# Audio tower on eight cores: unused matmuls taken out, small loads ahead of the frames, late projections in plain fp32

**Profile.** One profiled execution on the slowest core, in us unless ns is written; L12 is line 12 of the kernel. 1 busy time (PEld: TensorE's weight loads), 2 busy tenths in 40 slices (PEclk: granted clock), 3 DMA queues, 4 the chain that ended last, 5 costly groups with the idle time before them and its releaser, 6 DMA issues.

```text
span 101.4 us, 2048 instructions; the slowest of 8 cores (98.7 to 101.4 us)
## 1 busy us (share of the span) xinstructions
PE 91.1 (90%) x744; PEld 63.0 (62%) x744; DVE 66.2 (65%) x151; ACT 55.9 (55%) x101; POOL 40.7 (40%) x53
## 2 busy tenths in 40 slices
PE   5970898999999999599999999999999999998960
PEld 1300257578866556327899997787465677676950
DVE  0000915999498999973957692899898866836230
ACT  0501328953996970164798785999899420714000
POOL 7400000795086904561088540606419752470000
PEclk9999999999999999966999999999999999999999
DMA  1799997597984999993986000486600000002131
GB/s 17 207 238 313 345 266 229 165 359 178 311 244 87 272 225 216 165 228 99 355 235 228 6 0 0 119 294 203 227 0 6 0 0 0 3 0 49 58 143 54
DMA packets 13082, 15.58 MB, mean 154 GB/s; under 512 B 955, under 2 KB 10913, under 8 KB 13072
## 3 DMA queue, kind: packets, MB, share of 16 engines
q1 hardware_dynamic: 12254, 13.63, 48.5%
q10 hardware_dynamic: 818, 1.82, 6.2%
HBM read 14.69 MB, written 0.75 MB: 152 GB/s over the span
## 4 chain that ended last, share of the span: by engine, by line
PE 69%; DVE 10%; DMA 8%; issue 4%; ACT 3%; POOL 1%; SPq 0%; POOLq 0%; DVEq 0%
DMA columns<-in_columns 8%; PE unit_bank L624 8%; PE s_bank L381 8%; PE acc_pair L381 8%; PE acc L381 6%; PE s_bank L384 4%; PE acc_pair L432 4%; PE acc_pair L384 4%; PE turn_o_bank L381 3%; PE s_bank L538 3%; PE acc L384 3%; DVE gate_terms L1306 2%; ACT acts L738 2%; PE s_bank L428 2%; PE turn_o_bank L418 2%
## 5 line engine op out<-in xcount | busy, mean ns | idle before, releaser
L381 PE MATMUL acc_pair<-weights,acts 128*128 128x512 f32 (+2 forms) x48 | 14.7, 406 | 0.3 <-issue 0.3
L983 POOL TENSOR_TENSOR weights<-w_stage,weights 128x512 fp32r<-128x512 f32 x4 | 6.0, 1512 | 18.9 <-ACT weights L742 18.9
L381 PEld LDWEIGHTS acc_pair<-weights,acts 128*128 128x128 f32 (+2 forms) x48 | 8.4, 184 | 4.7 <-issue 2.7
L381 PE MATMUL acc<-weights,acts 128*127 128x512 f32 (+2 forms) x32 | 9.3, 401 | 0.0
L428 PE MATMUL s_bank<-h,ones 1*128 1x512 f32 x6 | 5.8, 1105 | 3.7 <-ACT rows_all L839 3.7
L384 PE MATMUL acc_pair<-weights,acts 128*128 128x512 f32 (+2 forms) x24 | 8.5, 393 | 0.0
L1004 POOL TENSOR_TENSOR qkv<-qkv,cos_all 128x506 f32<-128x506 f32 (+2 forms) x4 | 5.9, 1471 | 5.7 <-DVE swapped L1199 5.7
L776 ACT ACTIVATE unit_stage<-unit_stage 128x1024 f32<-128x1024 f32 x8 | 7.9, 1052 | 0.0
L994 POOL TENSOR_TENSOR wqkv_lo<-wqkv_stage,wqkv_hi 128x1024 fp32r<-128x1024 f32 x3 | 7.2, 2409 | 0.9 <-ACT wqkv_hi L770 0.9
L381 PEld LDWEIGHTS acc<-weights,acts 128*127 128x127 f32 (+2 forms) x32 | 5.3, 185 | 2.3 <-issue 1.6
L1145 DVE TENSOR_TENSOR acts<-columns,acts 128x16 fp32r<-128x16 f32 x1 | 0.2, 177 | 10.0 <-ACT acts L859 10.0
(11 more groups left out here) (189 smaller groups left out, 232.0 us busy)
## 6 DMA issues: line engine op xcount, KB each, us to landing
unit_stage<-in_ffn_units SPq DMA_DIRECT2D x4, 1024.0 KB, 8.7
w_stage<-in_ffn_units SPq DMA_DIRECT2D x2, 1024.0 KB, 7.6
row_stage<-in_ffn_units SPq DMA_DIRECT2D x2, 1024.0 KB, 10.3
wqkv_stage<-in_Wqkv SPq DMA_DIRECT2D x3, 512.0 KB, 16.7
w_stage<-in_W ACTq DMA_DIRECT2D x2, 512.0 KB, 14.2
w_stage<-in_Wo SPq DMA_DIRECT2D x4, 256.0 KB, 10.1
row_stage<-in_x_rows SPq DMA_DIRECT2D x1, 512.0 KB, 9.9
w_stage<-in_W SPq DMA_DIRECT2D x1, 512.0 KB, 13.8
```

Source lines behind the costliest of these rows:

```text
L381: nc.tensor.matmul(bank, lhs, rhs, start=first and n == 0, stop=False)
L983: nc.gpsimd.tensor_tensor(w_lo[:, k, :], w_raw[:, k, :], w_hi[:, k, :].bitcast(F32), ALU.subtract).then_inc(w_lo_s[True], 1)
```

**Timings so far.**

| what | value |
|---|---|
| three runs | 102.73, 102.85, 103.76 us |
| the profiled execution's own time | 103.18 us |
| span of its slowest core (4) | 101.4 us |
| spans of the eight cores | 98.7 to 101.4 us |
| granted TensorE clock, core 4 and the highest | 0.983 and 1.000 |
| busy: TensorE, VectorE, ScalarE, GpSimd | 91.1, 66.2, 55.9, 40.7 us |
| mean DMA rate | 154 GB/s |

**Task.**

```python
def tok(x, W, b, g1, b1, g2, b2):                 # 375 frames x 64 -> 23 tokens of 1024 -> 512
    x = x[:, :23 * 16, :].reshape(bsz, 23, 1024)
    x = layer_norm(x, g1, b1, 1e-6)
    return layer_norm(x @ W + b, g2, b2, 1e-6)

def attn(x, Wq, bq, Wk, bk, Wv, bv, Wo, bo):      # 16 heads in 4 groups, 32 wide, T = 23
    Q, K, V = rope(x @ Wq + bq), rope(x @ Wk + bk), x @ Wv + bv
    W = softmax(where(causal, Q @ K.T * 32 ** -0.5, min))
    return (W @ V) @ Wo + bo

def ffn(h, pweight, nweight, exps, bexps, mask_weight, scale, pbias, nbias, biasscale):
    soft = sigmoid(pweight) - sigmoid(nweight)    # 512 x 512 x 4 bits
    weight = einsum('oin,n->oi', soft, exps * sigmoid(mask_weight)) * scale[0]
    bias = bit_ste(einsum('on,n->o', pbias - nbias, bexps), 4) * biasscale[0]
    return einsum('bsi,oi->bso', h, weight) + bias

h = tok(x, ...)
h = h + attn(layernorm(h), ...)
h = h + ffn(layernorm(h), ...)
```

**Patch.** It does five things.

1. The three `keep_warm` calls (an fp32 product of ones, 512 columns wide, that nobody reads) are gone. The bias product of the FFN and the third row's product take places among the turns.
2. The columns are loaded first, then the row vectors, then the gates, all ahead of the frames. The gates come as one row (14 numbers) instead of being broadcast by the DMA to 128 partitions; a product with ones spreads them, and ScalarE copies them out.
3. VectorE makes the FFN's bias and the gate sums before it looks at the frames; before, the first stood in the middle of the x products and the second behind the last late x split.
4. All six blocks are projected in two parts. The late part of each is four plain fp32 products on the raw weights, from an unsplit copy of the turned h, instead of twelve fp32r products. Rope has five pieces instead of four.
5. The order of many instructions on all engines is another: the fold of y's last tile now stands behind the turns of h, and the units' products and tanhs have moved.

```diff
-ROPES = [(0, 2, EARLY_PART), (2, 4, EARLY_PART), (4, 5, WHOLE), (0, 4, LATE_PART)]
+ROPES = [(0, 2, True), (2, 4, True), (4, 5, True), (0, 4, False), (4, 5, False)]
...
+        hT_late = sb("hT_late", [P, KH, LATE_TOK])
...
+        gate_line = f_bias[0:1, 0:GATES]
...
             def load_gates():
-                sp.dma_start(gates[:], gates_in.partition_broadcast(P)).then_inc(gates_here, 16)
+                sp.dma_start(gate_line, gates_in.unsqueeze(0)).then_inc(gates_here, 16)
...
+            load_columns()
             load_row_vectors()
-            load_columns()
+            load_gates()
             load_frames(1)
...
+            def spread_gates():
+                pe.wait_ge(ones_set, 1)
+                pe.wait_ge(gates_here, 16)
+                nc.tensor.matmul(o_bank[:, 0:GATES], ones[0:1, :], gate_line, start=True, stop=True).then_inc(gates_acc, 1)
...
             def project_late(n):
 
-                bank, cols = b_bank(n), slice(n * P, (n + 1) * P)
                 pe.wait_ge(h_gained, n // B_BANK + 1)
-                pe.wait_ge(hT_hi_s, NT)
-                pe.wait_ge(wqkv_lo_s, n // 2 + 1)
+                pe.wait_ge(wqkv_here[n // 2], 16)
+                pe.wait_ge(hT_late_s, 1)
                 for k in range(KH):
-                    high_products(bank, wqkv_hi[:, k, cols], (hT_hi[:, k, 0:LATE_COLS],), k == 0)
-                    high_products(bank, wqkv_lo[:, k, cols], (hT_hi[:, k, 0:LATE_COLS],))
-                pe.wait_ge(hT_lo_s, NT)
-                for k in range(KH):
-                    mm = low_product(bank, wqkv_hi[:, k, cols], hT_lo[:, k, 0:LATE_COLS], k == KH - 1)
+                    mm = nc.tensor.matmul(b_bank(n), wqkv_raw[n // 2][:, k, n % 2 * P:(n % 2 + 1) * P], hT_late[:, k, :],
+                                          start=(k == 0), stop=(k == KH - 1))
                 mm.then_inc(b_acc, 1)
...
             warm_up()
+            spread_gates()
             spread_rows(0, 2)
-            spread_rows(2, 3)
-            keep_warm()
             x_turn(0)
             x_turn(1)
             x_turn(2)
+            spread_f_bias()
+            spread_rows(2, 3)
             x_turn(3)
-            keep_warm()
-            keep_warm()
             x_product(0, 0)
+            x_product(0, 1)
             x_product(1, 0)
             x_product(1, 1)
-            x_product(0, 1)
             fold_turn(0)
...
             project(3)
             project(4)
+            h_turn(2)
+            unit_product(2)
             project_late(0)
             project_late(1)
             project_late(2)
             project_late(3)
-            unit_product(2)
-            scores(0)
-            scores(1)
+            project_late(4)
+            project_late(5)
             unit_product(3)
             project(5)
-            scores(2)
+            scores(0)
...
+            def h_late():
+                act.wait_ge(h_turned, NT)
+                nc.scalar.activation(hT_late[:], turned(h_bank[2], LATE_TOK), ACT.Copy).then_inc(hT_late_s, 1)
...
+            def gates_out():
+                act.wait_ge(gates_acc, 1)
+                nc.scalar.activation(gates[:], o_bank[:, 0:GATES], ACT.Copy).then_inc(gates_spread, 1)
...
             extra_low()
+            ffn_bias()
+            gates_of_bits()
             x_statistics(0, 0)
             x_statistics(0, 1)
+            aggregate("x", 0)
+            x_low(0)
             x_statistics(1, 0)
+            w_low(0)
...
-            gates_of_bits()
             add_fold()
```

More of the change, by code:

```diff
@@ L78 @@
 A_BANKS, B_BANK = 3, 2
-EARLY_PART, LATE_PART, WHOLE = range(3)
-PARTED = 4
-ROPES = [(0, 2, EARLY_PART), (2, 4, EARLY_PART), (4, 5, WHOLE), (0, 4, LATE_PART)]
+ROPES = [(0, 2, True), (2, 4, True), (4, 5, True), (0, 4, False), (4, 5, False)]
 A_ROPES = 3
@@ L261, in rope_swap_of @@
         def rope_swap_of(i):
-            at, end, _ = ROPES[i]
-            n = rope_count(i)
+            at, end, early = ROPES[i]
+            n = A_TOK if early else LATE_TOK
             return swapped[:, i % 2, 0:(end - at) * n].rearrange("p (b t) -> p b t", t=n)
         def over_blocks(t, i):
-            at, end, _ = ROPES[i]
-            return t[:, rope_tokens(i)].unsqueeze(1).broadcast_to([P, end - at, rope_count(i)])
+            at, end, early = ROPES[i]
+            return t[:, rope_tokens(i)].unsqueeze(1).broadcast_to([P, end - at, A_TOK if early else LATE_TOK])
         def a_bank(n):
-            return early_bank[n % A_BANKS][:, 0:A_COLS if n < PARTED else TOK]
+            return early_bank[n % A_BANKS][:, 0:A_COLS]
         def b_bank(n):
-            return late_bank[n // B_BANK][:, n % B_BANK * P:n % B_BANK * P + LATE_COLS]
+            return late_bank[n // B_BANK][:, n % B_BANK * LATE_TOK:(n % B_BANK + 1) * LATE_TOK]
         def a_part(j):
             t, m = TILES[j]
-            return slice(t, t + m)
+            return slice(t - LATE_TOK, t - LATE_TOK + m)
         def heads_of(t, c):
@@ L410, in x_turn @@
                     pe.wait_ge(x_lo_s[0], X_PAIR * (n - X_BANKS + 1))
+                elif n == 1:
+                    pe.wait_ge(gates_spread, 1)
                 bank, pairs = x_bank[n % X_BANKS], KX // X_PAIR
@@ L473, in project @@
                 bank, cols = a_bank(n), slice(n * P, (n + 1) * P)
[L474 to L475 removed]
+                pe.wait_ge(hT_hi_s, 2)
                 pe.wait_ge(wqkv_hi_s, n // 2 + 1)
@@ L508, in v_turn @@
                 if r == 0:
-                    pe.wait_ge(hT_lo_s, NT)
+                    pe.wait_ge(hT_late_s, 1)
                 else:
-                    pe.wait_ge(b_out, B_BANK)
+                    pe.wait_ge(b_out, BLOCKS)
                 pe.wait_ge(zeroed, ZEROED_SLOTS)
@@ L556, in values @@
                 elif c == 1:
-                    pe.wait_ge(b_out, PARTED)
+                    pe.wait_ge(b_out, BLOCKS)
                 else:
@@ L652, in _ @@
             x_turn(5)
+            x_product(0, 2)
             x_product(0, 3)
-            x_product(1, 3)
-            x_product(1, 4)
             x_product(0, 4)
             x_product(0, 5)
-            spread_f_bias()
+            x_product(1, 3)
             x_product(0, 6)
             x_product(0, 7)
+            x_product(1, 4)
             x_product(1, 5)
+            y_fold(0)
             x_product(1, 6)
-            y_fold(0)
             x_product(1, 7)
@@ L666, in _ @@
             y_fold(1)
+            fold_turn(1)
             x_product(2, 1)
@@ L672, in _ @@
             x_product(2, 6)
-            fold_turn(1)
             x_product(2, 7)
-            y_fold(2)
             unit_product(0)
+            unit_product(1)
             h_turn(0)
             h_turn(1)
-            unit_product(1)
+            y_fold(2)
             project(0)
@@ L689, in _ @@
             project_late(3)
-            unit_product(2)
-            scores(0)
-            scores(1)
+            project_late(4)
+            project_late(5)
             unit_product(3)
             project(5)
-            scores(2)
+            scores(0)
             v_turn(0)
             v_turn(1)
+            scores(1)
+            unit_product(4)
+            unit_product(5)
+            scores(2)
             scores(3)
-            unit_product(4)
             values(0)
+            unit_product(6)
             values(1)
-            unit_product(5)
+            unit_product(7)
             wo_tile(0)
@@ L706, in _ @@
             wo_tile(1)
+            f_turn(0)
             wo_tile(2)
-            f_turn(0)
-            unit_product(6)
-            unit_product(7)
+            f_turn(1)
             f_tile(0)
-            f_turn(1)
             f_turn(2)
@@ L796, in evacuate @@
                 act.wait_ge(qkv_bias_here, 16)
[L797 to L800, removed]
+                dst, src = qkv[:, n, LATE_TOK:TOK] if n < ROPED else vT[:, EARLY:, 0:SEQ], a_bank(n)[:, 0:A_TOK]
                 if n == V_BLOCK:
@@ L807, in evacuate_late @@
                 act.wait_ge(b_acc, (n // B_BANK + 1) * B_BANK)
-                nc.scalar.activation(qkv[:, n, 0:LATE_TOK], b_bank(n)[:, 0:LATE_TOK], ACT.Identity, bias=qkv_bias[:, n:n + 1]).then_inc(b_out, 1)
+                dst, src = qkv[:, n, 0:LATE_TOK] if n < ROPED else vT[:, 0:EARLY, 0:SEQ], b_bank(n)
+                if n == V_BLOCK:
+                    src = src.rearrange("p (s q) -> p s q", q=SEQ)
+                nc.scalar.activation(dst, src, ACT.Identity, bias=qkv_bias[:, n:n + 1]).then_inc(b_out, 1)
             def spread_keys(early):
@@ L869, in _ @@
             extra_high()
+            gates_out()
+            gate_tanhs()
             rows_out(0)
             rows_out(1)
-            rows_out(2)
             x_high(0)
@@ L875, in _ @@
             x_high(2)
+            x_high(3)
             w_high(0)
-            x_high(3)
             w_high(1)
@@ L880, in _ @@
             x_high(5)
+            rows_out(2)
             x_high(6)
@@ L885, in _ @@
             w_high(4)
+            fold_out(0)
```

(109 more changed lines are left out.)

35 lines of the change are left out of this document (12 added, 23 removed).

**Forecast.** TensorE's own work, behind a head waiting for small loads, was taken to bound the kernel: 102.85 us less 2.7 (head), 1.5 (gate work) and 1 (projections) gave about 97.7 us, range 95.2 to 101.0 us.

**Effect.** New time over old: 0.9575, so faster.

| what | before | after |
|---|---|---|
| device time, median (all runs of this measurement) | 103.31 us | 99.51 us |
| ratio of the time after to the time before, 95% interval | | 0.9575 (0.9446 to 0.9704) |
| the profiled execution's own time | 103.18 us | 98.58 us |
| span of the slowest core in it | 101.4 us | 96.8 us |
| median span of its eight cores | 99.35 us | 94.35 us |

What follows compares the result with a forecast made beforehand.

Steps and rivals of the forecast that it cites:

- the first term: The head, up to the first x product: 2.7 us gained in the sum.
- the second: VectorE's gate work leaving the chain that ends in the second fold turn: 1.5 us in the sum.
- The head: Start to first x product: turns start near 10.7 us instead of 14.6, first product at about 17 us, 2.7 us gained.
- The middle of the x phase: At the fold turn at 41.57 us, TensorE's 1.0 us wait goes: 1 us, perhaps 1 more where the clock drops.
- The projections: Six late blocks take 4.6 us instead of 5.4 for four, blocks 4 and 5 fall; 2.2 us less, 1 us counted.
- The feared slow case: Gates' row lands late, VectorE's 7 us go first, first product at 22 us, kernel 104.5 us; slower by over 1%: 0.06.

Runs made afterwards that it cites:

- the second set: The unchanged kernel before, measured again beside the second set of experiments: 82 cores at full clock, median span 99.10 us (99.65 us with the first set).

**Why the prediction was right, and where a step failed.**

The kernel was forecast at 97.7 us (95.2 to 101.0), faster with a chance of 0.87, and took 99.5 us, or 0.9575 of the time before. The direction was right and so was the place of the gain, TensorE's own work and its head. Of the three terms of the sum, one was too large by more than half, one was too small, and the third had the right size for a wrong reason. That the sum comes so near is in part luck: 1.5 us too much in the first term and 1.2 us too little in the second nearly cancel.

**The main cause of the gain, in the median core, is that the three unused 512-column fp32 products no longer stand on TensorE ahead of the x products.** Taken out of the kernel before, alone, they bring the median span of the cores at full clock (a mean granted clock of at least 0.99) from 99.65 to 97.00 us; put back into the changed kernel, they bring it from 94.55 to 97.10 us. That is about 2.6 us of a difference of 5.1 us. For the device time, which the slowest core sets, this cause is not shown at that size: with the products put back the changed kernel took 99.74 us in the median of four runs and 99.51 us without them, and 99.34 us against 98.58 us at the least. Between the slowest cores of the two profiled runs the largest part of the 4.6 us, 3.35 us, lies between the first x product and the first projection (29.41 to 26.06 us).

**The head was put at 2.7 us and gave 1.2 us.** The step was that the turns can start near 10.7 us and the first x product at 17 us, against 19.74 us before. Two things were wrong in it. The 19.74 us were those of the slowest core, read from its chain (19.18 us in its timeline), where the median core had 18.61 us in the timeline; in the changed kernel the cores start it between 16.8 and 18.8 us, 17.40 us in the median. On the slowest core the head gave only 0.35 us. And the forecast put the gates' row on the slow side only, landing as late as the columns had. It lands well before that and still costs: its product stands on TensorE right behind the warm-up product, waits for a load that takes 5.73 us to land (TensorE is idle for 2.46 us of it), and holds back two row products that had run at 3.1 to 6.9 us in idle time. They now take 3.61 us, from 8.10 to 11.70 us, right ahead of the first turn. In the kernel before with the small loads, the gate work and GpSimd's fold roots moved ahead, the unused products left in, the first x product came 1.27 us later. In the run with a second warm-up product in the idle time the same two row products took 1.97 us, so 3.61 us is close to half speed. The Trainium skill, in "TensorE: Matmul & The Clock Gate", section "What's actually happening", has the clock gate at half rate by default until the engine has been busy for a while; the two durations agree with it.

**The middle of the x phase was put at 1 us, or 2 on a core whose clock drops in it, and counted as 1.5; it gave 2.7 us.** The wait at the second fold turn did come from VectorE's gate work: with only GpSimd's order mended the same 1.0 us of waiting moved to the turn of h, and with the gate work moved ahead as well the wait was gone and the stretch from the first x product to the first projection shrank by 1.06 us. The drops in the clock are gone too: cores 4 and 6 before had a mean clock of 0.983 and took 29.41 and 29.34 us for this stretch where the others took 27.8 us, and no core after has less than 0.995. So such a core lost 1.6 us, and not the 1 us of the forecast. What the sum left out is that the bias product leaves this stretch as it enters the head; it was charged to the head and not credited here. The 1.65 us that the stretch lost beyond that experiment contain it, and were not separated further.

**The projections were put at 2.2 us less work on TensorE, of which 1 us would count; they gave 0.9 us.** The number fits and the two steps behind it do not. A late block was to take 0.77 us, by columns alone from a 512-column product. It took 0.92 us: a 115-column fp32 product is two matmuls, each with a weight load of its own, and they follow one another every 3.57 / 32 = 0.11 us, the pace that the fp32r products of 116 columns had too (0.89 / 8). So six blocks cost 5.5 us instead of 5.4 us for four, and blocks 4 and 5 pay 1.2 us less, a net of 1.0 us. The Trainium skill gives a weight load in "TensorE: Matmul & The Clock Gate", section "LDWEIGHTS (loading the stationary operand)", as its columns divided by 1.2 in nanoseconds, which makes 107 ns for 128 columns; the trace's 0.11 us agrees. Then half of the gain was to be lost to a busy VectorE. That was wrong: with the late parts made of three fp32r products again, the changed kernel's 2.5 us of added TensorE work appeared in full, 30.00 us instead of 27.45 us between the first projection and the first output product. VectorE's busy share of 94% was not a bound, since TensorE did not wait for it there.

**The feared slow case did not come.** VectorE's bias and gate work ahead of the frames was priced at some 7 us; it ran from 8.35 to 12.2 us, 3.9 us. The operation that took 2.45 us behind the late splits takes 0.29 us there. At the former place GpSimd was busy with a low part of the projection weights (32.84 to 35.24 us, and VectorE's operation from 32.95 to 35.40 us); at the new one GpSimd was idle. In the run that only mended GpSimd's order, the same operation came behind GpSimd's and took 0.29 us as well. The Trainium skill, in "GPSIMD Engine Reference", section "Specifications", says that GpSimd shares its SBUF interfaces with VectorE and that they contend when a VectorE instruction is in a two-port mode or has two SBUF inputs; this operation has two inputs, and its durations agree. It was not the only one: in the run that mended GpSimd's order two operations with a single input, 128 x 4, took 1.95 and 2.38 us beside GpSimd's, where they take 0.16 and 0.23 us in the changed kernel; no row shows in which mode they ran.

**What stays open.** In the median core the unused products explain 2.6 us and the projections 1.0 us; the gate work with the loads gains nothing there (0.6% of the device time). Of 5.1 us about 1.5 us remain, or 1.0 us against the 99.10 us that the kernel before had in the second set. They lie in the bias product and the third row's product moved among the turns, where they stand in for the unused ones, and in the new order around the turns of h. No run separates these. Nor is it shown what makes up the gain of the slowest core. The changed kernel's warm-up product also starts at 2.98 us instead of 1.11 us, since GpSimd sets the ones later; whether that makes TensorE reach its full pace later was not tried.

**What to carry to other kernels.**

Price a filler product by what it delays on a saturated engine: 3.7 us of unused products gave back 2.6 us in the median core when removed, the rest being lost to slower turns and to later stages that were not ready sooner. Then look at the slowest core apart from the median: with the filler all eight cores took 25.5 us for the stretch behind it, without it 25.1 to 26.1 us, and in the device time, which the slowest core sets, the products cost 0.2 us by the medians of four runs and 0.8 us by the fastest, not 2.6 us. When a small load is moved to the front, look at the order on the engine that consumes it: a product that waits for 14 numbers first holds back every product behind it, ready or not. And for narrow matmuls count matmuls with their weight loads, not columns: four fp32 products beat twelve fp32r ones at 115 columns (0.92 us against 1.34 us) because they are eight matmuls and not twelve, at the same 0.11 us each.

**What the runs showed of the hardware that was not expected.**

The clock row does not show the slow start: on core 5 of the changed kernel the bias product took 1.71 us and the third row's product 2.00 us, on core 0 both took 1.05 us, and the granted clock reads 1.00 on both cores from 8 to 20 us. Durations have to be read there. The chains of core 5 and then of core 0:

```profile
14.42 1.71 PE s_bank L630 x2
16.13 2.00 PE s_bank L431 x2
```

```profile
14.40 1.05 PE s_bank L630 x2
15.45 1.05 PE s_bank L431 x2
```

This is also what sets these two cores apart: the first x product comes at 16.8 us on core 0 and at 18.8 us on core 5, the stretch behind it takes 25.32 and 26.06 us, and the two spans are 94.0 and 96.8 us.

At 115 columns the pace no longer follows the columns, in fp32 and fp32r alike. The late products in the changed kernel, by tile (duration min/median/max in ns, then first and last start):

```profile
L499 PEld LDWEIGHTS acc_pair<-hT_late,wqkv_stage x32: 192/192/192, 55.4 to 58.9; 128*128 128x128 f32 x32
L499 PE MATMUL acc_pair<-hT_late,wqkv_stage x32: 275/275/275, 55.5 to 59.0; 128*128 128x115 f32 x32
```

There is one load for each of the 32 matmuls of 16 products. The fp32r projections of 254 columns run at 0.96 / 8 = 0.12 us a matmul, which is what 0.23 us for 512 columns gives by columns; those of 116 columns run at 0.11 us, so half the columns bought almost nothing. That the weight load is this floor fits its 128 columns in all three cases, but no run changes the width of the weights alone.
